# Scans on eight cores: two kinds of loads move from SyncE's queue to ScalarE's, and one addition from GpSimd to VectorE

## The chip, the cores and the metric

One Trainium2 chip, eight cores, each of which computes one image of a batch of eight with the same program and without talking to the others. A core has five engines with a queue of instructions each: TensorE (PE; its weight loads are listed as PEld), VectorE (DVE), ScalarE (ACT), GpSimd (POOL) and SyncE (SP), which only issues transfers. ScalarE's queue can issue transfers too; in the views such issues are listed as SPq and ACTq. The metric is the device time of the slowest core in microseconds.

## The reference

The kernel computes one block of a network: a group norm, a gated Toeplitz mixer with its residual, a second norm, and then four selective scans over the image, whose sum is normed, gated, projected and added to the input. The change touches the scans alone. What they compute, for each direction (rows, columns, and both of them backwards):

```
ys = _ssd_chunk_scan(xs_h, dt, A, Bs, Cs, R) + xs_h * Dmat
y = ys[:, :, 0] + ys[:, ::-1, 2] + unT(ys[:, :, 1]) + unT(ys[:, ::-1, 3])
```

Inside a chunk a scan has a part from the chunk itself (scores of C and B, weighted by exp of the sums of the rates between two positions, times x * dt), a part from the state that the chunks before it left, and the new state. `xs_h * Dmat` is the skip term.

## The kernel before

The image is 56 x 56 tokens of 384 channels in 12 heads. A chunk is one row or one column of 56 tokens. The four directions are two pairs: P = 0 walks columns, P = 1 rows, and each pair works forwards on partitions 0 to 55 and backwards on 64 to 119 at the same time. A unit is one chunk of one pair. There are 112 units, n = 0 to 111, with P = n % 2 and c = n // 2. Two chunks of both pairs are a batch (four units, 28 batches); eight units are a group (14 groups), for which the rates are loaded, summed and exponentiated together.

Since a pair goes from both ends, every position is visited twice. In the first half (c < 28) the result of a visit is stored to DRAM; in the second half (c >= 28) that first visit is loaded again and added. In the first half the skip term of all directions is added once instead, to the result of P = 0.

What each engine does for a unit, in the order written out by hand for it, with semaphores between the engines:

- TensorE (loop at L1626): `from_state`, `to_state`, `scores` of the next unit, two slices of `spans` for a later one, `sums` once a group, `turn` (transposes of B and C two units ahead), `within`. The spans go to two PSUM buffers, which ScalarE empties.
- ScalarE (L1687): two exponentials of spans (L1675), three copies of the transposed B and C (L1660 to L1662), which the scores of a later unit need; once a group the decays (L1669) and the copies of the rates (L1653).
- VectorE (L1753): the result of the unit before (L1745; L1747 and L1750 where a first visit is added in a second step, P = 1 in the second half), the fade of the part from the state (L1727), the next state (L1733), the weighted scores (L1718).
- GpSimd (L1534): `keep` (L1502), `step_in` (L1484) and `to_end` (L1493) of the next unit. In the first half it also multiplies the skip term for P = 0 (L1509) and adds it to the faded part (L1516); in the second half it adds the first visit for P = 0 (L1524). VectorE's result waits for these sums.
- SyncE issues every transfer, in one order (L1434 to L1462): rates (ten issues a group, L1390 and L1392), loads of x, B and C (twelve a batch, L1401 to L1406), in the second half first visits (six a batch, L1430 and L1432), then stores (six a batch, L1412 and L1414), which wait for the results of the batch.

Of the kernel before, what the change touches and what calls it, by code (L numbers as in the profile page):

```python
# [1240 lines left out]
def scans(nc, a, ident, span_masks, z_dram, u_dram, bc_dram, first_drams, y_drams, ahead):  # L1241
# [4 lines left out]
    with ExitStack() as ctx:  # L1246
# [25 lines left out]
        ds, skip = S.sb("ds", [128, NDIR, DI]), S.sb("skip", [128, DI])  # L1272
# [58 lines left out]
        def additions(n):  # L1331

            P, c = unit(n)
            return c + 1 if P == 0 else 0
# [13 lines left out]
        def wait_stored(eng, P, batch):  # L1348

            after(eng, stored[P][batch % 2], stores_ahead(batch) * 3 * 16)  # L1350
            if batch == MIDDLE + 2:
                eng.wait_ge(carried[P], 4 * 16)

# [25 lines left out]
        def _(sp):  # L1379
            there, back = slice(0, SIDE), slice(HALF, HALF + SIDE)  # L1380
            values = lambda k: slice(k * 2 * NS, (k + 1) * 2 * NS)

            def load_rates(g):

                after(sp, rates_ready, g - 1)
                for P in range(PAIRS):
                    image = u_dram[0].rearrange("(w h) c -> w h c", h=SIDE)[:, :, XW:UW]
                    c = g * CHUNKS
                    forwards = image[:, c:c + CHUNKS] if P == 0 else image[c:c + CHUNKS].rearrange("w h c -> h w c")
                    sp.dma_start(raw[g % 2][there, P], forwards).then_inc(rates_in[g % 2], 16)  # L1390
                    for j in range(CHUNKS):
                        sp.dma_start(raw[g % 2][back, P, j], chunk(u_dram[1], P, c + j, 1)[:, XW:UW]).then_inc(rates_in[g % 2], 16)  # L1392
# [30 lines left out]
            def load_first(P, batch):  # L1423

                s, c, twin = batch % 2, 2 * batch, NBATCH - 1 - batch
                sp.wait_ge(stored[P][twin % 2], (stores_ahead(twin) + 1) * 3 * 16)
                sp.wait_ge(first_blank, PAIRS * 2)
                if batch > MIDDLE + 2:
                    done(sp, y_ready, (c - 3) * PAIRS + P)
                sp.dma_start(first[P][s][there], two_chunks(first_drams[P], P, c)).then_inc(first_in[P][s], 16)  # L1430
                for j in range(2):
                    sp.dma_start(first[P][s][back, j], chunk(first_drams[P], P, c + j, 1)).then_inc(first_in[P][s], 16)  # L1432

            sp.wait_ge(raw_blank, 4)  # L1434
            load_rates(0)
            for P in range(PAIRS):
                load(P, 0)
            load_rates(1)
# [5 lines left out]
            for batch in range(NBATCH):  # L1444
                if batch % 2 == 0 and batch // 2 + 2 < NG:
                    load_rates(batch // 2 + 2)
# [5 lines left out]
                if MIDDLE + 1 < batch + 1 < NBATCH and batch > MIDDLE:  # L1452
                    for P in range(PAIRS):
                        load_first(P, batch + 1)
# [14 lines left out]
        def _(pool):  # L1469
# [34 lines left out]
            def skip_term(n):  # L1504
# [3 lines left out]
                after(pool, added[P], additions(n) - 1)  # L1508
                pool.tensor_tensor(skip[:], buffer(u, n)[:, 0:DI], ds[:, 0], ALU.mult).then_inc(skipped, 1)  # L1509

            def add_skip(n):

                P, c = unit(n)
                done(pool, toff_ready, n)
                pool.wait_ge(skipped, c + 1)
                pool.tensor_tensor(toff[P][:], toff[P][:], skip[:], ALU.add).then_inc(added[P], 1)  # L1516
# [17 lines left out]
            for n in range(UNITS):  # L1534
# [7 lines left out]
                elif P == 0:  # L1542
                    add_skip(n)
# [4 lines left out]
        def _(pe):  # L1548
# [52 lines left out]
            def within(n):  # L1601
# [38 lines left out]
        def _(act):  # L1640
# [3 lines left out]

            def take_rates(g):
# [31 lines left out]

            take_rates(0)
            decays(0)
# [381 lines left out]
```

## Time and profile before

| | us |
|---|---|
| median of 3 runs | 1139.46 (1136.17 to 1152.0) |
| the profiled execution, its own time | 1135.09 |
| its span on core 7, the slowest | 1133.3 |
| spans of the eight cores | 1114.3 to 1133.3 |
| TensorE busy | 944.1 (83%) |
| VectorE busy | 587.5 (52%) |
| GpSimd busy | 523.2 (46%) |
| ScalarE busy | 516.0 (46%) |
| SyncE's transfers (queue q1): packets, share of 16 engines | 151470, 49.2% |

The busy shares are of the whole program, whose stages have different limits. The scans take the stretch from about 601 us to 1053 us of the span. Times inside the trace are counted from the start of the span. A matmul's end is modelled, so a full TensorE row says that work was always in flight. Idle time in brackets behind a row is time that the engine waited just before it, with what ended the wait.

### The profile page before, as it was taken

Reading aid. Unit: us, or ns where it says so; the run is one execution under the profiler, and the core shown is the slowest. Engines: PE = TensorE matmul, PEld = TensorE weight load, DVE = VectorE, ACT = ScalarE, POOL = GpSimd, SP = SyncE. Lnnn points to the kernel's source line nnn. Section 1 sums busy time; section 2 is a strip of 40 time slices with the busy share of each in tenths; the row PEclk is TensorE's granted clock in tenths of the full one; section 3 lists DMA queues with packets and bytes.
Section 4 is the critical chain, followed back from the end, with each engine's and each line's share of the span. In section 5 each row is a group of like instructions: output and inputs, shape, how many; then the busy total and the mean of one; then the engine's idle time right before and its main releaser. Section 6 shows DMA issues by size and latency. Waiting matters only on the chain. (4 is left out here: it accounts for less than half of the span.)

```text
span 1133.3 us, 33756 instructions; the slowest of 8 cores (1114.3 to 1133.3 us)
## 1 busy us (share of the span) xinstructions
PE 944.1 (83%) x13774; PEld 817.9 (72%) x13774; DVE 587.5 (52%) x1004; ACT 516.0 (46%) x1125; POOL 523.2 (46%) x571
## 2 busy tenths in 40 slices
PE   2299996989896968999844999999899788898298
PEld 1277775989895955777743888888798778796176
DVE  1622221011135735888982566666567566677463
ACT  2144442434433315779853544444444334341385
POOL 2310000000005034764512999999968667688341
PEclk9999998889897978999986999999989889899599
DMA  9266687688705001243664654666645565552871
GB/s 179 79 176 190 183 199 170 224 212 204 204 2 160 1 9 65 77 152 115 187 190 115 160 136 133 163 163 174 181 109 144 161 171 142 156 165 88 198 193 49
DMA packets 152339, 163.68 MB, mean 144 GB/s; under 512 B 73801, under 2 KB 146089, under 8 KB 150122
## 3 DMA queue, kind: packets, MB, share of 16 engines
q1 hardware_dynamic: 151470, 149.31, 49.2%
q10 hardware_dynamic: 716, 12.21, 4.0%
q8 instruction: 110, 1.80, 0.7%
q14 instruction: 43, 0.35, 0.1%
HBM read 101.55 MB, written 66.46 MB: 148 GB/s over the span
## 5 line engine op out<-in xcount | busy, mean ns | idle before, releaser
L1675 ACT ACTIVATE sc_e<-sc_ps_diff 128x384 f32<-128x384 f32 x224 | 100.0, 503 | 220.3 <-PE sc_ps_diff L1574 219.8
L1613 PE MATMUL sc_ps_yd<-sc_xdt,sc_m 64*56 64x32 f32 x5376 | 167.3, 217 | 29.3 <-DVE sc_y L1745 24.8
L1613 PEld LDWEIGHTS sc_ps_yd<-sc_xdt,sc_m 64*56 64x56 f32 x5376 | 154.6, 132 | 45.0 <-issue 34.1
L1574 PE MATMUL sc_ps_diff<-sc_rates,kernel_span_masks 128*128 128x96 bf16 x2352 | 125.2, 211 | 3.6 <-ACT sc_e L1675 1.7
L1574 PEld LDWEIGHTS sc_ps_diff<-sc_rates,kernel_span_masks 128*128 128x128 bf16 x2352 | 108.7, 101 | 11.3 <-issue 3.2
L110 POOL TENSOR_TENSOR mo_gl<-space,mo_gh 96x1344 fp32r<-96x1344 f32 x1 | 4.4, 4393 | 229.0 <-ACT mo_gh L703 229.0
L1493 POOL TENSOR_TENSOR sc_xdd<-sc_xdt,sc_ecum 128x384 f32<-128x384 f32 x112 | 97.0, 866 | 16.0 <-issue 1.7
L1484 POOL TENSOR_TENSOR sc_xdt<-sc_u 128x384 f32<-128x384 f32 x112 | 94.4, 843 | 20.4 <-PE sc_ps_yd L1613 16.2
L1718 DVE TENSOR_TENSOR sc_m<-sc_e,sc_ps_misc 128x672 f32<-128x672 f32 x112 | 94.3, 842 | 16.0 <-PE sc_ps_misc L1582 16.0
L650 ACT COPY tp_o<-tp_ps_op 56x896 f32<-56x896 f32 x36 | 59.4, 1650 | 88.5 <-PE tp_ps_op L605 88.5
L1745 DVE TENSOR_TENSOR sc_y<-sc_ps_yd,sc_toff 128x384 f32<-128x384 f32 x84 | 46.8, 558 | 100.9 <-POOL sc_toff L1516 37.9
L1502 POOL TENSOR_TENSOR sc_kept<-sc_state,sc_ecum 128x384 f32<-128x384 f32 x112 | 94.0, 839 | 0.0
L660 DVE TENSOR_TENSOR space<-tp_ps_tp,space 96x448 f32<-96x448 f32 x42 | 23.1, 612 | 136.3 <-PE tp_ps_tp L615 136.2
L919 POOL TENSOR_TENSOR si_u<-si_u,si_part 128x448 f32<-128x448 f32 x56 | 66.4, 1187 | 49.8 <-ACT si_part L1004 44.3
L1591 PE MATMUL sc_ps_os<-sc_state,sc_bct 64*64 64x192 f32 x896 | 71.4, 354 | 1.5 <-DVE sc_state L1733 1.0
L605 PE MATMUL tp_ps_op<-ta_right,ta_left 112*56 112x56 f32 x576 | 56.4, 278 | 19.4 <-DMA ta_left<-gated_w 11.0
L605 PEld LDWEIGHTS tp_ps_op<-ta_right,ta_left 112*56 112x56 f32 x576 | 55.9, 190 | 19.9 <-DMA ta_left<-gated_w 11.3
L1727 DVE TENSOR_TENSOR sc_toff<-sc_ps_os,sc_ecum 128x384 f32<-128x384 f32 x112 | 61.7, 551 | 16.1 <-PE sc_ps_os L1598 15.8
L136 PE MATMUL pr_ps_qv<-mw_wh,pr_xh 128*112 128x384 f32 x168 | 59.7, 356 | 10.2 <-DVE pr_xh L110 8.3
L517 DVE TENSOR_TENSOR pr_xo<-pr_qv 112x576 f32<-112x576 f32 x28 | 21.2, 758 | 90.5 <-ACT pr_qv L552 79.9
L1107 DVE SCALAR_TENSOR_TENSOR si_ps_c<-space,sw_cw,si_ps_c 128x448 f32<-128x448 f32 x112 | 66.9, 679 | 1.0 <-PE si_ps_c L955 1.0
L1598 PE MATMUL sc_ps_os<-sc_xdd,sc_bz 64*64 64x192 f32 x896 | 65.9, 340 | 0.8 <-issue 0.3
(209 smaller groups left out, 2191.9 us busy)
## 6 DMA issues: line engine op xcount, KB each, us to landing
sc_u<-u SPq DMA_DIRECT2D x56, 178.5 KB
sc_u<-u SPq DMA_DIRECT2D x112, 89.2 KB
so_y<-y SPq DMA_DIRECT2D x28, 336.0 KB, 9.5
toeplitz<-tables SPq DMA_DIRECT2D x56, 126.0 KB
gated_w<-pr_xo SPq DMA_DIRECT2D x56, 126.0 KB
gated_h<-pr_xo SPq DMA_DIRECT2D x56, 126.0 KB
bc<-space SPq DMA_DIRECT2D x14, 448.0 KB
u<-space SPq DMA_DIRECT2D x14, 448.0 KB
```

The costliest lines, as they stand in the source:

```text
L605: ins = pe.matmul(op[at % 2][:, r // PER, r % PER * SIDE:(r % PER + 1) * SIDE], left[s][:, :, c], right[s][:, :, c], start=True, stop=True)
L919: pool.tensor_tensor(u[n % 2][:, 1], u[n % 2][:, 1], part[tap % NPART][:], ALU.add).then_inc(p_taps, 1)
L1107: ins = dve.scalar_tensor_tensor(out=out, in0=window(k, n, tap), scalar=weight(k, tap), in1=out, op0=ALU.mult, op1=ALU.add)
L1484: pool.tensor_tensor(heads(xdt[P][:]), heads(buffer(u, n)[:, 0:DI]), steps, ALU.mult).then_inc(xdt_ready[P], 1)
L1493: pool.tensor_tensor(xdd[P][:].rearrange("p t (h c) -> p t h c", h=HEADS), halves(xdt[P]), to_the_end, ALU.mult).then_inc(xdd_ready[P], 1)
L1502: pool.tensor_tensor(split(kept[P]), split(state[P]), whole, ALU.mult).then_inc(kept_ready[P], 1)
L1574: ins = pe.matmul(diff_ps[:, t % 2, at * GH:(at + 1) * GH], span_masks.spans(q), rates[g % 2][:, r].rearrange("p x h -> p (x h)"), start=( ...
L1591: ins = pe.matmul(off_ps[part(d), half], bct[n % AHEAD][part(half), 1 - half, part(d)], state[P][part(half), d], start=True, stop=True)
L1598: ins = pe.matmul(st_ps[part(half), d], buffer(bz, n)[part(d), 0], xdd[P][part(d), half], start=True, stop=True)
L1613: ins = pe.matmul(yd_ps[half * HALF:half * HALF + SIDE, cols], m_[P][rows, h], xdt[P][rows, cols], start=True, stop=True)
L1675: act.activation(e[g % 2][:, :, :, at.start:at.stop].rearrange("p x h q -> p (x h) q"), diff_ps[:, t % 2, 0:len(at) * GH].rearrange("p (q ...
L1718: dve.tensor_tensor(m_[P][:], e[n // GROUP % 2][:, n % GROUP], scored.unsqueeze(1).to_broadcast([128, HEADS, SIDE]), ALU.mult).then_inc(m_ ...
```

## The change

- Rates and first visits are issued by ScalarE instead of SyncE. Twenty issues for groups 0 and 1 stand ahead of ScalarE's first copy of rates, ten for group 2 behind it, ten for group 3 behind the second copy; in the loop, ten issues for group g + 4 follow the last unit of group g. First visits of the next batch follow the second unit of a batch.
- In the first half VectorE adds the skip term for P = 0, as a second addition behind its sum of the two parts. GpSimd still multiplies it, into one of two buffers. TensorE's next `within` waits for the first of the two additions.

```diff
-        ds, skip = S.sb("ds", [128, NDIR, DI]), S.sb("skip", [128, DI])
+        ds, skip = S.sb("ds", [128, NDIR, DI]), S.sb2("skip", [128, DI])
...
+        def adds_after(n):
+            P, c = unit(n)
+            return n >= 0 and (P == 0) == (c < SECOND)
...
@@ sync
-            sp.wait_ge(raw_blank, 4)
-            load_rates(0)
             for P in range(PAIRS):
                 load(P, 0)
-            load_rates(1)
...
             for batch in range(NBATCH):
-                if batch % 2 == 0 and batch // 2 + 2 < NG:
-                    load_rates(batch // 2 + 2)
...
-                if MIDDLE + 1 < batch + 1 < NBATCH and batch > MIDDLE:
-                    for P in range(PAIRS):
-                        load_first(P, batch + 1)
@@ gpsimd
-                after(pool, added[P], additions(n) - 1)
-                pool.tensor_tensor(skip[:], buffer(u, n)[:, 0:DI], ds[:, 0], ALU.mult).then_inc(skipped, 1)
-
-            def add_skip(n):
-                ...
-                pool.tensor_tensor(toff[P][:], toff[P][:], skip[:], ALU.add).then_inc(added[P], 1)
+                if c >= 2:
+                    done(pool, y_ready, n - 2 * PAIRS)
+                pool.tensor_tensor(skip[c % 2][:], buffer(u, n)[:, 0:DI], ds[:, 0], ALU.mult).then_inc(skipped, 1)
...
-                elif P == 0:
-                    add_skip(n)
@@ tensor
-                if (n - 1) % PAIRS and (n - 1) // PAIRS >= SECOND:
-                    pe.wait_ge(visited, (n - 1) // PAIRS + 1 - SECOND)
+                if adds_after(n - 1):
+                    pe.wait_ge(visited, visits(n - 1))
@@ scalar
+            def load_rates(g):
+                after(act, rates_ready, g - 1)
+                ...
+                    act.dma_start(raw[g % 2][there, P], forwards).then_inc(rates_in[g % 2], 16)
+                    for j in range(CHUNKS):
+                        act.dma_start(raw[g % 2][back, P, j], ...).then_inc(rates_in[g % 2], 16)
+
+            def load_first(P, batch):
+                ...
+                act.dma_start(first[P][s][there], ...).then_inc(first_in[P][s], 16)
+                for j in range(2):
+                    act.dma_start(first[P][s][back, j], ...).then_inc(first_in[P][s], 16)
...
+            act.wait_ge(raw_blank, 4)
+            load_rates(0)
+            load_rates(1)
             take_rates(0)
+            load_rates(2)
             decays(0)
...
             take_rates(1)
+            load_rates(3)
...
+                if n % GROUP == GROUP - 1 and g + 4 < NG:
+                    load_rates(g + 4)
+                batch = n // (2 * PAIRS)
+                if n % (2 * PAIRS) == 1 and MIDDLE < batch < NBATCH - 1:
+                    for P in range(PAIRS):
+                        load_first(P, batch + 1)
@@ vector
+                if adds_after(n):
+                    dve.tensor_tensor(mine, yd_ps[:, 0:DI], toff[P][:], ALU.add).then_inc(visited, 1)
+                    if P == 0:
+                        dve.wait_ge(skipped, c + 1)
+                        more = skip[c % 2][:]
+                    else:
+                        wait_first(dve, P, c // 2)
+                        more = first[P][c // 2 % 2][:, c % 2]
+                    dve.wait_ge(visited, visits(n))
+                    dve.tensor_tensor(mine, mine, more, ALU.add).then_inc(y_ready[P], 1)
+                else:
+                    dve.tensor_tensor(mine, yd_ps[:, 0:DI], toff[P][:], ALU.add).then_inc(y_ready[P], 1)
```

How the order moves, at three places. In the rows `x4` is that many issues or operations in a row; `sc_raw<-u` are rates, `sc_u<-u` and `sc_bz<-bc` the loads, `sc_first<-first` first visits, `y<-sc_y` stores.

SyncE, one batch of the second half and the start of the next, before:

```order
L1401 DMA sc_u<-u 56x2x408
L1403 DMA sc_u<-u 56x408 x2
L1404 DMA sc_bz<-bc 56x2x128
L1406 DMA sc_bz<-bc 56x128 x2
L1430 DMA sc_first<-first 56x768
L1432 DMA sc_first<-first 56x384 x2
L1430 DMA sc_first<-first 56x2x384
L1432 DMA sc_first<-first 56x384 x2
L1412 DMA y<-sc_y 56x768
L1414 DMA y<-sc_y 56x384 x2
L1390 DMA sc_raw<-u 56x4x72
L1392 DMA sc_raw<-u 56x72 x4
```

and now:

```order
L1400 DMA sc_u<-u 56x2x408
L1402 DMA sc_u<-u 56x408 x2
L1403 DMA sc_bz<-bc 56x2x128
L1405 DMA sc_bz<-bc 56x128 x2
L1411 DMA y<-sc_y 56x768
L1413 DMA y<-sc_y 56x384 x2
L1411 DMA y<-sc_y 56x2x384
L1413 DMA y<-sc_y 56x384 x2
```

Only loads and stores are left on it.

ScalarE, the end of a group's last unit and the unit behind it, now (before, the four rows of transfers are not there and the rest is the same):

```order
L1655 COPY sc_bct<-sc_ps_misc 64x128
L1656 COPY sc_bct<-sc_ps_misc 64x64
L1624 DMA sc_raw<-u 56x4x72
L1626 DMA sc_raw<-u 56x72 x4
L1624 DMA sc_raw<-u 56x4x72
L1626 DMA sc_raw<-u 56x72 x4
L1669 ACTIVATE sc_e<-sc_ps_diff 128x96x4
L1669 ACTIVATE sc_e<-sc_ps_diff 128x96x3
L1654 COPY sc_bct<-sc_ps_misc 128x128
L1655 COPY sc_bct<-sc_ps_misc 64x128
L1656 COPY sc_bct<-sc_ps_misc 64x64
```

The ten issues stand between the copies of one unit and the exponentials of the next.

ScalarE, the start of the scans, before:

```order
L1642 ACTIVATE sc_e<-kernel_ident 128x1
L1653 COPY sc_rates<-sc_raw 128x4x12 x6
L1669 ACTIVATE sc_ecum<-sc_ps_cum 128x384
L1675 ACTIVATE sc_e<-sc_ps_diff 128x96x4
L1675 ACTIVATE sc_e<-sc_ps_diff 128x96x3
```

and now (ahead of the copy the pair of rows stands four times, behind it twice; each is shown once):

```order
L1614 ACTIVATE sc_e<-kernel_ident 128x1
L1624 DMA sc_raw<-u 56x4x72
L1626 DMA sc_raw<-u 56x72 x4
...
L1647 COPY sc_rates<-sc_raw 128x4x12 x6
L1624 DMA sc_raw<-u 56x4x72
L1626 DMA sc_raw<-u 56x72 x4
...
L1663 ACTIVATE sc_ecum<-sc_ps_cum 128x384
L1669 ACTIVATE sc_e<-sc_ps_diff 128x96x4
```

Twenty issues now stand ahead of the first copy and ten between it and the decays.

## Rows read from the trace of the kernel before

**Rows 1.** Line L1727, the fade: duration ns, first and last start, shape.
```profile
L1727 DVE TENSOR_TENSOR sc_toff<-sc_ps_os,sc_ecum x112: 543/548/559, 628.8 to 1045.2; 128x384 f32<-128x384 f32 x112
```

**Rows 2.** Timeline of VectorE, middle of the scans: start us, us, engine, line, operation.
```profile
832.52 0.56 DVE L1727 TENSOR_TENSOR sc_toff<-sc_ps_os,sc_ecum 128x384 f32<-128x384 f32 x1 [0.21 <-PE sc_ps_os L1598]
```

**Rows 3.** Windows: length, then PE, PEld, DVE, ACT, POOL busy, clock, DMA share, GB/s.
```profile
820.00:830.00 10.00, 8.48 (x144) 7.91 (x144) 4.34 (x8) 2.79 (x12) 5.91 (x7) 0.66 0.47 136
850.00:860.00 10.00, 8.76 (x244) 7.87 (x243) 7.32 (x13) 5.27 (x21) 9.33 (x11) 1.00 0.65 181
931.31:938.37 7.06, 7.06 (x197) 6.60 (x195) 5.29 (x11) 3.70 (x11) 6.01 (x8) 1.00 0.42 106
938.37:944.91 6.54, 6.54 (x185) 6.09 (x183) 5.28 (x11) 2.89 (x10) 6.00 (x8) 1.00 0.49 124
```

**Rows 4.** Waits in the scans, then SyncE's from 832.5 to 990: total us, times, longest.
```profile
DVE sc_y L1745 <- POOL sc_toff L1516: 37.9, 25, 1.9
...
POOL sc_toff L1524 <- DMA sc_first<-first: 29.5, 8, 8.0
...
SPq L1412 <- DVE sc_y L1750: 2.1, 2, 1.3
```

**Rows 5.** Timeline of SyncE's queue: three blocks of ten issues, and what follows each.
```profile
602.30 0.31 SPq L1390 DMA_DIRECT2D sc_raw<-u  x1
...
606.89 0.42 SPq L1401 DMA_DIRECT2D sc_u<-u  x1
...
612.75 0.42 SPq L1390 DMA_DIRECT2D sc_raw<-u  x1
...
618.52 0.41 SPq L1439 DMA_DIRECT2D sc_ds<-ds  x1
...
867.45 0.43 SPq L1390 DMA_DIRECT2D sc_raw<-u  x1
...
874.44 0.42 SPq L1401 DMA_DIRECT2D sc_u<-u  x1
```

**Rows 6.** Timeline of GpSimd, first half: the skip term's addition and the next operation.
```profile
715.35 1.00 POOL L1516 TENSOR_TENSOR sc_toff<-sc_toff,sc_skip 128x384 f32<-128x384 f32 x1
716.30 0.84 POOL L1502 TENSOR_TENSOR sc_kept<-sc_state,sc_ecum 128x384 f32<-128x384 f32 x1
```

**Rows 7.** Timeline of TensorE: two stops, in the brackets behind the row.
```profile
821.52 0.50 PE L1613 MATMUL sc_ps_yd<-sc_xdt,sc_m 64*56 64x32 f32 x13 [2.67 <-issue]
...
852.16 1.38 PE L1613 MATMUL sc_ps_yd<-sc_xdt,sc_m 64*56 64x32 f32 x46 [1.24 <-DVE sc_y L1745]
```

**Rows 8.** Timeline of one undisturbed unit, 937.55 to 940.82: scores, exponentials, transposes, copies.
```profile
937.55 0.27 PE L1582 MATMUL sc_ps_misc<-sc_bct 64*64 64x56 f32 x4
...
938.48 0.85 ACT L1675 ACTIVATE sc_e<-sc_ps_diff 128x384 f32<-128x384 f32 x2 [1.49 <-PE sc_ps_diff L1574]
...
938.66 0.29 PE L1556 MATMUL sc_ps_misc<-kernel_ident,sc_bz 128*128 128x128 f32 x1
...
939.77 0.20 ACT L1662 COPY sc_bct<-sc_ps_misc 64x64 f32<-64x64 f32 x1
...
940.82 0.27 PE L1582 MATMUL sc_ps_misc<-sc_bct 64*64 64x56 f32 x4
```

**Rows 9.** Timeline of ScalarE and its queue in the Toeplitz stage.
```profile
218.03 1.65 ACT L650 COPY tp_o<-tp_ps_op 56x896 f32<-56x896 f32 x1 [1.45 <-PE tp_ps_op L605]
218.04 0.34 ACTq L638 DMA_DIRECT2D ta_left<-gated_w  x1
...
218.41 0.66 ACTq L639 DMA_DIRECT2D ta_right<-tables  x1
```

**Rows 10.** Timeline at the start of the scans: decays, second copy of rates, unit 0's spans.
```profile
610.64 0.49 ACT L1669 ACTIVATE sc_ecum<-sc_ps_cum 128x384 f32<-128x384 f32 x1 [1.30 <-PE sc_ps_cum L1563]
...
624.36 0.89 ACT L1653 COPY sc_rates<-sc_raw 128x48 bf16<-128x48 bf16 x6
...
628.67 1.07 PE L1574 MATMUL sc_ps_diff<-sc_rates,kernel_span_masks 128*128 128x96 bf16 x21
```

More of the change, by code:

```diff
@@ L1333, in additions, with visits @@
             P, c = unit(n)
-            return c + 1 if P == 0 else 0
+            return c + 1 - SECOND if P == 0 and c >= SECOND else 0
+        def adds_after(n):
+            P, c = unit(n)
+            return n >= 0 and (P == 0) == (c < SECOND)
+        def visits(n):
+            return len([k for k in range(n + 1) if adds_after(k)])
         def stores_ahead(batch):
@@ L1352, in wait_stored @@
                 eng.wait_ge(carried[P], 4 * 16)
+        there, back = slice(0, SIDE), slice(HALF, HALF + SIDE)
         def positions(t):
@@ L1421, in carry @@
                 sp.dma_start(theirs[there, 1 - j], mine[back, j]).then_inc(carried[P], 16)
[L1423 to L1432, printed above, removed]
-            sp.wait_ge(raw_blank, 4)
-            load_rates(0)
             for P in range(PAIRS):
                 load(P, 0)
-            load_rates(1)
             sp.dma_start(ds[:], a["ds"][0].partition_broadcast(128)).then_inc(ds_in, 16)
@@ L1643, in _ @@
             act.wait_ge(warm, 1)
+            def load_rates(g):
+                after(act, rates_ready, g - 1)
+                for P in range(PAIRS):
+                    image = u_dram[0].rearrange("(w h) c -> w h c", h=SIDE)[:, :, XW:UW]
+                    c = g * CHUNKS
+                    forwards = image[:, c:c + CHUNKS] if P == 0 else image[c:c + CHUNKS].rearrange("w h c -> h w c")
+                    act.dma_start(raw[g % 2][there, P], forwards).then_inc(rates_in[g % 2], 16)
+                    for j in range(CHUNKS):
+                        act.dma_start(raw[g % 2][back, P, j], chunk(u_dram[1], P, c + j, 1)[:, XW:UW]).then_inc(rates_in[g % 2], 16)
+            def load_first(P, batch):
+                s, c, twin = batch % 2, 2 * batch, NBATCH - 1 - batch
+                act.wait_ge(stored[P][twin % 2], (stores_ahead(twin) + 1) * 3 * 16)
+                act.wait_ge(first_blank, PAIRS * 2)
+                if batch > MIDDLE + 2:
+                    done(act, y_ready, (c - 3) * PAIRS + P)
+                act.dma_start(first[P][s][there], two_chunks(first_drams[P], P, c)).then_inc(first_in[P][s], 16)
+                for j in range(2):
+                    act.dma_start(first[P][s][back, j], chunk(first_drams[P], P, c + j, 1)).then_inc(first_in[P][s], 16)
             def take_rates(g):
@@ L1696, in _ @@
                     take_rates(g + 2)
+                if n % GROUP == GROUP - 1 and g + 4 < NG:
+                    load_rates(g + 4)
+                batch = n // (2 * PAIRS)
+                if n % (2 * PAIRS) == 1 and MIDDLE < batch < NBATCH - 1:
+                    for P in range(PAIRS):
+                        load_first(P, batch + 1)
         @block.vector
```

19 lines of the change are left out of this document (removed).

## The prediction

> **What bounds the kernel now.** I read the views in this order: time of each stage, the waits inside the scans, then the order of instructions in one unit. All numbers are of core 7, the slowest. The change touches the scans alone, so everything before and after them is taken as it is.
>
> The scans' loop runs from the first fade at 628.8 us to the last at 1045.2 [rows 1], 416.4 us for 112 units, and its middle lies at 832.52 [rows 2]: 203.7 us for the first 56 units, 212.7 for the other 55 steps. What could it be? The windows over two undisturbed pairs of units [rows 3] show TensorE busy for all of 6.54 us, and for 7.06 in the pair that also holds the sums (0.52 more, once in four pairs). So TensorE's own pace is 3.27 us a unit, and the floor of the loop is 111 x 3.27 + 13 x 0.52 = 369.8 us. Above it lie 46.6 us: 203.7 - (56 x 3.27 + 7 x 0.52 = 186.8) = 16.9 in the first half, 29.7 in the second.
>
> In the **second half** the waits name the cause [rows 4]: GpSimd waited 29.5 us for first visits to land, in eight waits of up to 8.0. SyncE itself waits little between 832.5 and 990, 2.1 us for VectorE's results at most [rows 4], because it is issuing: the ten issues for the rates began at 867.45 and the next load at 874.44 [rows 5]. Eight units need 10 issues for rates, 24 for loads, 12 for first visits, 12 for stores: 58. At the price of an undisturbed block, 4.59 us for ten [rows 5], that is 26.6 us, as much as TensorE's 8 x 3.27 + 0.52 = 26.7; with the slower blocks (5.77, 6.99) it is more. SyncE's queue is the bound there.
>
> In the **first half** VectorE waited 37.9 us, 25 times, for GpSimd's addition of the skip term [rows 4]. GpSimd spends 0.95 us on it (715.35 to the next start at 716.30 [rows 6]), once a pair, as the eighth operation of about 0.87; the second half's seven take 6.00 of 6.54 us [rows 3].
>
> **The change, part by part.**
>
> *GpSimd loses the addition.* 28 times 0.95 us. It is left with seven operations a pair, what it has in the second half, where it keeps up with 6.54. The added buffer for the skip term frees it of the old wait. *VectorE gains the same addition,* split into two operations, as it already has it for the other direction in the second half: there 5.28 of 6.54 us are busy [rows 3]. TensorE's next products wait for the first of the two, not for the second. Its new wait, for the multiplied skip term, has the next unit's fade queued behind it; GpSimd multiplies that term right behind the unit before, so it should be there. I cost this at nothing; the cover is VectorE's 1.26 us of idle time a pair, without which each pair would pay the length of the addition. The first half then falls to TensorE's pace, but for one stop that has another cause: 2.67 us in which nothing shown was waited for, and a granted clock of 0.66 in the ten us around its end, 3.4 us more [rows 3, 7]. I keep these 6.1.
>
> *SyncE loses 22 of 58 issues.* 36 remain for 26.7 us, some 17 to 25 us by the same blocks, so it is no bound. All of the excess of the second half can go. Gain so far: 46.6 - 6.1 = 40.5 us.
>
> *ScalarE gains them.* This is the term that decides. In a unit, counted from the start of TensorE's scores at 937.55 [rows 8], the exponentials start at 0.93, the transposes end at 1.40 and the last copy ends at 2.42; the next scores, at 3.27, need those copies. From the first exponential to the last copy ScalarE needs 1.49 us if it runs without waiting. When the ten issues for rates come behind unit 7 of a group, the following unit's exponentials wait for them. Where does the burst start? The row of the Toeplitz stage shows an issue that begins 0.01 us after the copy ahead of it, while that copy runs for 1.65 [rows 9]; so an issue waits for what the copies wait for, not for their end. I take 1.5 (bounds 1.4, the end of the transposes, and 2.2, the last copy).
>
> How long is it? No row has ten issues on ScalarE's queue. Its own pairs cost 0.34 and 0.66 us [rows 9], SyncE's blocks of the very same transfers 4.59, 5.77 and 6.99. I take 5.2, the middle of the first two, which are blocks on a queue not yet crowded; 3.7 (ten of 0.37) and 7.0 are the ends. Then the copies of the following unit end at 1.5 + 5.2 + 1.49 = 8.2, and the scores that need them were due at 6.54: TensorE stops for 1.65 us (0.95 at a block of 4.6, over 4 at 7.0). What such a stop does to the clock is bounded by two rows: after 1.24 us without work the clock stayed at full, after 2.67 it fell to its lower level, half speed, and took 3.4 us [rows 3, 7]. 1.65 is nearer to the first; I take 0.5 us. Ten bursts lie inside the loop (groups 0 to 9): 10 x 2.15 = 21.5 us.
>
> *First visits on ScalarE:* six issues, 2.8 us, thirteen times, behind the second unit of a batch. 1.5 + 2.8 = 4.3, and the next exponentials start at 3.27 + 0.93 = 4.2: 0.1 us each, 1 in all (nothing to 18 at the ends). Those for the next batch's first unit are out at 2.9 and are needed three units on, at 9.8 or later.
>
> *The start.* Twenty issues now stand ahead of the first copy of rates, ten more ahead of the first exponentials. 602.3 + 10.4 + 0.9 for the copies + 5.2 = 618.8, where the decays began at 610.64 [rows 10]: 8.2 us late. The fourth block, behind the second copy of rates (which ended at 625.25), puts the seventeenth exponential at 625.25 + 8.2 + 5.2 = 638.7; TensorE's spans of unit 0 need it, and start at 639.2 where it was 628.67. The start costs 10.5 us (4.5 to 18 at the ends). SyncE's loads now come 4.6 us sooner, which nothing at the start waits for.
>
> **Sum:** 46.6 - 6.1 - 21.5 - 1 - 10.5 = 7.5 us gained. The profiled execution took 1135.1 us, so 1127.6; the median of the three runs shown is 1139.5, the lowest 1136.2, so I name 1130. Two per cent is 22.8 us, and less than that a measurement of this kernel may not tell from nothing.
>
> A rule of the Trainium skill speaks against the change: DMA: Bandwidth & Descriptors, section Issuing engines are not separate DMA queues, says that issuing from several engines saves only the sequencer's time to initiate, usually small next to the transfer. The trace does not agree that it is small here: the blocks of [rows 5] take SyncE's whole stretch. By the rule the second half would keep its stops, which is the third rival below.
>
> **Rivals.**
>
> 1. *The burst is cheap.* ScalarE's queue holds few transfers, and its issues cost 0.37 as the first of the pair did, start to start [rows 9]. A block of 3.7 ends at 1.4 + 3.7 + 1.49 = 6.6, and TensorE does not stop; the start costs 4.5. 46.6 - 6.1 - 4.5 - 1 = 35 gained: 1100. At 4.6 a block the gain is 46.6 - 6.1 - 9.5 - 8.1 = 23. So faster by over 2% means blocks of 4.6 or less. For it: the first ten issues of the scans were at that price. Against it: the second issue of the pair took 0.66. 28%.
>
> 2. *Slower: the two queues hold each other up.* The second issue of the pair on ScalarE's queue took 0.66 [rows 9]. If that is the price, a block is about 7.0 (as SyncE's worst), TensorE stops for 1.5 + 7.0 + 1.49 - 6.54 = 3.5 us and the clock falls each time, 1.7 more: 52 us. First visits (4.2 a burst) cost 0.7 each, 9; the start 18. 46.6 - 6.1 - 52 - 9 - 18 = 38 lost: 1173. Break-even is a block of about 5.5, two per cent slower one of about 6.5. 13%. The Trainium skill, Perfetto Trace Analysis, section DMA Instruction — HWDGE, has the descriptor generator locked by one sequencer at a time, which would make this case; the first issue of that pair, 0.34 us, as short as SyncE's shortest (0.31 at 602.30), speaks against it.
>
> 3. *The transfers, not their issue, are late in the second half.* Then only the first half gains, 16.9 - 6.1 = 10.8, the start costs 10.5 and seven bursts 15: 15 lost, 1150. Against it: the stops stand where SyncE was busy with rates. 9%.
>
> The forecast has 50%.
>
> **The numbers.** 1130 is the likeliest case. Its own range, with blocks of 4.7 to 5.7, is about 1118 to 1143. The range for all, 1104 to 1153, takes in most of the first rival and the third, and leaves out the second and the far end of the first. Faster by over 2%: the first rival and a little of the forecast, 0.31. Slower by over 2%: the second rival and a little of the third, 0.14. The rest, 0.55, is within 2%.
>
> **What would show it.** In the profile after: in the first half no wait of VectorE for GpSimd's sum, and fades 3.27 us apart between bursts; GpSimd's waits for first visits gone; SyncE idle between batches. The burst would show as ten rows on ScalarE's queue, with a stop of TensorE ahead of its scores two units later, once in eight units, for ten groups, and the first fade about 10 us later in the stage. The forecast is wrong if a block is under 4.6 or over 5.7 us, if the burst starts only behind the last copy, or if GpSimd still waits for first visits.

## The result and the profile after

The change made the kernel slower: 1148.5 us (median of 8 runs, 1141.24 to 1161.82) against 1137.56 for before (median of 8), a ratio of 1.0113, 95% interval 1.0090 to 1.0135. The forecast was a gain of 7.5 us; the medians are 10.9 us apart the other way. 1148.5 lies inside the range for all cases, 1104 to 1153, but outside that of the forecast's own case, 1118 to 1143. In some executions the cores of one die show a lower granted clock and the time is some per cent longer; all medians from here on leave those out, and the changed kernel's is then 1147.8. The profiled execution took 1141.24 us; its slowest core is now core 0.

The page after, first its span and busy times:

```profile
span 1139.5 us, 33731 instructions; the slowest of 8 cores (1124.2 to 1139.5 us)
...
PE 941.5 (83%) x13774; PEld 819.3 (72%) x13774; DVE 605.5 (53%) x1032; ACT 515.9 (45%) x1125; POOL 502.0 (44%) x543
```

GpSimd lost 21 us of work and VectorE gained 18, as meant; TensorE has the same work. The fade, now at L1732, in the form of [rows 1]:

```profile
L1732 DVE TENSOR_TENSOR sc_toff<-sc_ps_os,sc_ecum x112: 543/549/559, 633.6 to 1052.6; 128x384 f32<-128x384 f32 x112
```

Windows of the same core after, columns as in [rows 3]: an undisturbed pair of units, three pairs with a burst of ten issues in them, then both halves of the loop.

```profile
765.72:772.27 6.55, 6.55 (x183) 6.09 (x183) 5.29 (x9) 2.89 (x10) 5.61 (x8) 1.00 0.24 72
663.74:673.01 9.27, 7.48 (x194) 6.64 (x193) 5.38 (x10) 3.67 (x11) 6.42 (x8) 1.00 0.61 163
754.47:765.72 11.25, 8.67 (x194) 7.84 (x193) 5.38 (x9) 3.80 (x11) 6.40 (x8) 0.85 0.74 200
846.79:860.56 13.77, 10.45 (x193) 9.38 (x192) 5.37 (x9) 3.80 (x11) 6.41 (x9) 0.69 0.58 150
633.63:846.79 213.16, 196.87 (x5128) 180.56 (x5127) 148.47 (x252) 95.29 (x331) 165.74 (x193) 0.96 0.50 137
846.79:1052.60 205.81, 187.19 (x4849) 168.14 (x4848) 145.15 (x247) 83.67 (x292) 165.17 (x193) 0.97 0.55 148
```

Between bursts a pair of the first half takes 6.55 us, TensorE's own pace, where [rows 1, 2] gave 203.7 us for 28 pairs, 7.3 each. But the pair with a burst takes 9.3 to 13.8 instead of 7.06. One burst, of ScalarE, its queue and TensorE:

```profile
781.78 0.27 PE L1554 MATMUL sc_ps_misc<-sc_bct 64*64 64x56 f32 x4
...
782.71 0.79 ACT L1669 ACTIVATE sc_e<-sc_ps_diff 128x384 f32<-128x384 f32 x2 [0.85 <-PE sc_ps_diff L1546]
783.24 0.33 ACTq L1624 DMA_DIRECT2D sc_raw<-u  x1
783.40 0.26 ACT L1654 COPY sc_bct<-sc_ps_misc 128x128 f32<-128x128 f32 x1
783.60 0.68 ACTq L1626 DMA_DIRECT2D sc_raw<-u  x1
...
784.31 1.39 ACTq L1626 DMA_DIRECT2D sc_raw<-u  x3
...
785.73 0.43 ACTq L1624 DMA_DIRECT2D sc_raw<-u  x1
786.19 3.09 ACTq L1626 DMA_DIRECT2D sc_raw<-u  x4
789.39 0.95 ACT L1669 ACTIVATE sc_e<-sc_ps_diff 128x384 f32<-128x384 f32 x2 [5.23 <-issue]
...
790.73 0.20 ACT L1656 COPY sc_bct<-sc_ps_misc 64x64 f32<-64x64 f32 x1
...
790.99 0.47 PE L1554 MATMUL sc_ps_misc<-sc_bct 64*64 64x56 f32 x4 [2.49 <-ACT sc_bct L1656]
```

The mechanism is the one forecast. The burst starts 1.46 us after the scores at 781.78 and ends at 789.28; exponentials and copies follow, and TensorE stops 2.49 us for the last of them. The block took 6.05 us where 5.2 was assumed. Waits in the scans after (core 0), to be read against [rows 4] (core 7):

```profile
ACT sc_e L1669 <- issue: 47.9, 10, 6.1
...
PE sc_ps_misc L1554 <- ACT sc_bct L1656: 19.5, 14, 3.3
...
POOL sc_toff L1498 <- DMA sc_first<-sc_y: 1.5, 1, 1.5
```

ScalarE's waits for "issue" stand behind its blocks of transfers, and TensorE's waits for the copies are their price. The old waits are gone: 37.9 us for GpSimd's sum, 29.5 for first visits. What is left of the latter is 1.5 us for the rows that are carried over in the middle.

The start after, ScalarE with its queue, then TensorE:

```profile
599.23 0.33 ACTq L1624 DMA_DIRECT2D sc_raw<-u  x1
...
607.00 2.59 ACTq L1626 DMA_DIRECT2D sc_raw<-u  x4
609.63 0.89 ACT L1647 COPY sc_rates<-sc_raw 128x48 bf16<-128x48 bf16 x6 [10.44 <-issue]
...
615.92 0.49 ACT L1663 ACTIVATE sc_ecum<-sc_ps_cum 128x384 f32<-128x384 f32 x1 [5.39 <-issue]
...
634.77 0.79 ACT L1669 ACTIVATE sc_e<-sc_ps_diff 128x384 f32<-128x384 f32 x2 [4.66 <-issue]
```

```profile
635.41 1.05 PE L1546 MATMUL sc_ps_diff<-sc_rates,kernel_span_masks 128*128 128x96 bf16 x21 [1.72 <-ACT sc_e L1669]
```

Twenty issues hold ScalarE for 10.44 us, then ten for 5.39 and ten for 4.66, and TensorE's spans of unit 0 wait for the last of these.

Means over the eight cores of the profiled executions, in us (start: from VectorE's first operation of the scans to the first fade; first half: from there to the 57th fade; second half: from the 57th to the last):

| | start | first half | second half |
|---|---|---|---|
| before | 26.0 | 202.4 | 210.1 |
| after | 34.2 | 213.2 (first pair 12.4, before 7.9) | 203.9 |

### The profile page after: what moved, and what is told of

Read it like the earlier page. It is cut to its first block and busy times, and to the rows that moved or that the text cites. A ratio compares the mean times of both kernels' runs of the same rounds, so it can differ in the third digit from the quotient of the medians.

```text
span 1139.5 us, 33731 instructions; the slowest of 8 cores (1124.2 to 1139.5 us)
## 1 busy us (share of the span) xinstructions
PE 941.5 (83%) x13774; PEld 819.3 (72%) x13774; DVE 605.5 (53%) x1032; ACT 515.9 (45%) x1125; POOL 502.0 (44%) x543
## 5 line engine op out<-in xcount | busy, mean ns | idle before, releaser
L1585 PE MATMUL sc_ps_yd<-sc_xdt,sc_m 64*56 64x32 f32 x5376 | 163.6, 215 | 8.2 <-issue 4.8
L1585 PEld LDWEIGHTS sc_ps_yd<-sc_xdt,sc_m 64*56 64x56 f32 x5376 | 150.6, 129 | 22.9 <-issue 10.4
L1546 PE MATMUL sc_ps_diff<-sc_rates,kernel_span_masks 128*128 128x96 bf16 x2352 | 128.9, 214 | 12.7 <-ACT sc_e L1669 6.8
L1546 PEld LDWEIGHTS sc_ps_diff<-sc_rates,kernel_span_masks 128*128 128x128 bf16 x2352 | 111.6, 102 | 21.6 <-issue 11.8
L1473 POOL TENSOR_TENSOR sc_xdd<-sc_xdt,sc_ecum 128x384 f32<-128x384 f32 x112 | 101.6, 907 | 26.0 <-ACT sc_ecum L1663 11.3
L1732 DVE TENSOR_TENSOR sc_toff<-sc_ps_os,sc_ecum 128x384 f32<-128x384 f32 x112 | 61.7, 551 | 14.8 <-PE sc_ps_os L1570 14.7
L154 PE MATMUL si_ps_t<-sw_wxh,si_uh 128*112 128x256 f32 (+1 forms) x168 | 55.6, 331 | 11.7 <-DVE si_ul L110 10.5
```

The lines of the kernel that those rows point to most:

```text
L1473: pool.tensor_tensor(xdd[P][:].rearrange("p t (h c) -> p t h c", h=HEADS), halves(xdt[P]), to_the_end, ALU.mult).then_inc(xdd_ready[P], 1)
L1546: ins = pe.matmul(diff_ps[:, t % 2, at * GH:(at + 1) * GH], span_masks.spans(q), rates[g % 2][:, r].rearrange("p x h -> p (x h)"), start=( ...
L1585: ins = pe.matmul(yd_ps[half * HALF:half * HALF + SIDE, cols], m_[P][rows, h], xdt[P][rows, cols], start=True, stop=True)
```

## The experiments

Theory A: the loss is ScalarE's time. Blocks of ten issues stop TensorE and drop its clock, and the start is late. Theory B: transfers on ScalarE's queue cost something wherever they stand. Theory C: VectorE's second addition costs time. Theory D comes with the last two runs. All edits are to the changed kernel unless said otherwise, and are shown in part. The results in one table; each ratio is to before, run beside it on the same chip, the rest are means over the eight cores of one execution as above. The chips differ little: before has a median of 1134.1 to 1135.4 us on the four of them.

| kernel | median us | ratio, 95% interval | start | first half | second half |
|---|---|---|---|---|---|
| skip_only | 1132.0 | 0.998 (0.995 to 1.002) | 26.1 | 198.3 | 214.6 |
| rates_act | 1148.0 | 1.012 (1.007 to 1.017) | 34.0 | 212.9 | 204.5 |
| first_act | 1117.0 | 0.984 (0.980 to 0.988) | 26.1 | 197.1 | 197.2 |
| spread2 | 1121.6 | 0.989 (0.984 to 0.994) | 34.1 | 194.9 | 198.1 |
| start_sp | 1136.2 | 1.001 (0.998 to 1.003) | 25.6 | 212.1 | 204.1 |
| burst7 | 1127.3 | 0.993 (0.991 to 0.996) | 34.1 | 200.1 | 198.8 |
| spread_start | 1108.8 | 0.978 (0.974 to 0.982) | 25.8 | 190.2 | 200.3 |
| spread_all | 1103.2 | 0.971 (0.967 to 0.975) | 25.8 | 190.2 | 194.7 |
| **first_sp** | **1094.3** | **0.965 (0.963 to 0.967)** | 25.7 | 191.0 | 187.2 |
| skip_pool | 1105.8 | 0.974 (0.972 to 0.977) | 25.5 | 198.0 | 188.5 |
| extra_act | 1110.6 | 0.979 (0.974 to 0.984) | 25.8 | 204.5 | 186.5 |
| extra_sp | 1119.3 | 0.988 (0.982 to 0.993) | 26.5 | 204.3 | 190.7 |

### skip_only: the addition on VectorE alone

The kernel before with the change's additions, and no transfer moved:

```diff
-                elif P == 0:                              # @@ gpsimd
-                    add_skip(n)
+                if adds_after(n):                         # @@ vector
+                    dve.tensor_tensor(mine, yd_ps[:, 0:DI], toff[P][:], ALU.add).then_inc(visited, 1)
+                    ...
+                    dve.tensor_tensor(mine, mine, more, ALU.add).then_inc(y_ready[P], 1)
```

> VectorE adds the skip term, and all transfers stay on SyncE's queue as before. Theory A (what cost the time after the change is the bursts of ten issues on ScalarE: a stop of TensorE of about 2.2 us and a clock fall of 1.7 us each): the first half falls from about 203 us to 193, the start and the second half stay, 1127 us. Theory C (VectorE's second addition is what cost time in the first half): the first half stays at 203 us or grows, 1137 us or more. If SyncE's 46 issues per eight units in the first half are already too many, 1133 us.

Windows of both halves on its core 3, and two waits of the second:

```profile
627.50:822.40 194.90, 189.89 (x5129) 176.30 (x5128) 147.90 (x253) 93.93 (x329) 167.09 (x195) 0.99 0.57 156
822.40:1042.80 220.40, 190.98 (x4849) 173.79 (x4848) 144.04 (x248) 83.72 (x292) 166.15 (x193) 0.93 0.50 142
```

```profile
POOL sc_toff L1528 <- DMA sc_first<-first: 27.9, 6, 6.4
PE sc_ps_yd L1615 <- DVE sc_y L1757: 27.7, 11, 5.1
```

Six cores have a first half of 192 to 197 us, as theory A says; the other two (208 and 209) ran 70 us of it and more at a granted clock of 0.81, 7.60 us a pair, with TensorE at work throughout. Theory C falls. But the whole gained nothing that the interval shows: the second half, still waiting for first visits, grew by 4.5 us. Over the eight cores TensorE's stops behind `sc_y`, the result that waits for first visits, grew there from 19.5 to 22.5 us a core. Why a sooner first half makes the second longer while SyncE is its bound was not tested.

### rates_act, first_act: which of the two kinds of transfer

rates_act has first visits back on SyncE's queue, first_act all rates (start and loop):

```diff
# rates_act
-            def load_first(P, batch):        # @@ scalar
+            def load_first(P, batch):        # @@ sync, where it was before
# first_act
-            def load_rates(g):               # @@ scalar
+            def load_rates(g):               # @@ sync, where it was before
```

> The changed kernel with first visits back on SyncE's queue; rates stay on ScalarE's. Theory A: start and ten bursts are untouched, so the first half stays at 213 us and the start 8 us late. The second half shows what first visits on ScalarE cost it: 1148 us if nothing, 1138 us if their thirteen bursts cost the 9 us that it lies above four rate bursts over TensorE's floor. If SyncE, with 48 issues per eight units, falls behind again: 1155 us.

> The changed kernel with all rates back on SyncE's queue, where they were; first visits stay on ScalarE's and VectorE adds the skip term. Theory A: no start cost, no bursts of ten; first half 193 us, second half 183 us of TensorE's own pace and some 10 of small stops, so 1112 us. Theory B (transfers on ScalarE's queue cost wherever they stand, six as ten): second half as after the change, 204 us, so 1123 us. If SyncE with 46 issues per eight units is the bound in both halves: 1130 us.

Rates are the loss. Without them on ScalarE's queue the kernel is 1.6% faster than before (5 us above theory A's number), with them alone 1.2% slower. In rates_act the second half is undisturbed between bursts, and the bursts cost more than in the changed kernel. Its core 3, a pair between bursts, a pair with one, and the stop in that one:

```profile
913.57:927.05 13.48, 9.39 (x197) 8.48 (x195) 5.38 (x10) 3.79 (x11) 6.04 (x8) 0.75 0.68 189
927.05:933.59 6.54, 6.54 (x184) 6.08 (x182) 5.19 (x10) 2.89 (x10) 6.00 (x8) 1.00 0.22 63
```

```profile
920.29 0.47 PE L1568 MATMUL sc_ps_misc<-sc_bct 64*64 64x56 f32 x4 [4.09 <-ACT sc_bct L1659]
```

Its blocks of ten in the second half average 6.38 us over the eight cores (5.70 in the changed kernel). So first visits on ScalarE looked free here, and that was misleading, as first_sp shows below.

### spread2 and burst7: the same issues in other portions

spread2 puts two issues behind each of five units; burst7 seven behind the last of a group and three behind the second of the next.

```diff
-                if n % GROUP == GROUP - 1 and g + 4 < NG:
-                    load_rates(g + 4)
+                at, g4 = (n + 1) % GROUP, (n + 1) // GROUP + 3
+                if 4 <= g4 < NG and at < 5:                               # spread2
+                    load_rates(g4, range(2 * at, min(2 * at + 2, PAIRS * (1 + CHUNKS))))
+                if 4 <= g4 < NG and at in (0, 2):                         # burst7
+                    load_rates(g4, range(7) if at == 0 else range(7, 10))
```

> The changed kernel, but the ten issues of rates in the loop stand two behind each of five units and not ten behind one; the start and first visits stay. Theory A: two issues (1.1 us) fit between the copies' wait and the next exponentials, so ten stops with their clock falls go, 39 us, less some 4 of what is left: 1113 us, the first fade still 8 us late. Theory B (the issues cost what they cost wherever they stand): 1148 us.

> The changed kernel, but in the loop seven issues of rates stand behind one unit and three behind the unit after the next. Theory A (an issue costs only what lies beyond 3.55 us a block, and the clock falls only where TensorE stops for more than about 1.7 us): a block of seven is 3.9 us, TensorE stops for 0.4, the clock stays, so 1121 + 10 x 0.4 = 1125 us. If each issue costs its share wherever it stands (seven tenths of the 27 us between ten in one block and two in each of five): 1140 us.

Both go theory A's way, though spread2 stays 8 us above its number and burst7 2. spread2, core 4, three units:

```profile
696.46 0.27 PE L1554 MATMUL sc_ps_misc<-sc_bct 64*64 64x56 f32 x4
...
697.90 0.31 ACTq L1628 DMA_DIRECT2D sc_raw<-u  x1
...
698.24 1.92 ACTq L1628 DMA_DIRECT2D sc_raw<-u  x1
...
699.73 0.27 PE L1554 MATMUL sc_ps_misc<-sc_bct 64*64 64x56 f32 x4
...
701.19 0.31 ACTq L1628 DMA_DIRECT2D sc_raw<-u  x1
...
701.53 0.42 ACTq L1628 DMA_DIRECT2D sc_raw<-u  x1
...
703.01 0.27 PE L1554 MATMUL sc_ps_misc<-sc_bct 64*64 64x56 f32 x4
```

The scores stay 3.27 and 3.28 us apart, even over an issue of 1.92 us: all of it fits beside the copies and ahead of the next exponentials. The ten bursts were worth 26 us of the kernel (1147.8 to 1121.6). In burst7 the stops ahead of scores in the first half add up to 2.2 us a core, 0.4 a burst, where 0.4 was expected; the largest are 1.48 us on core 0 and this one on core 2:

```profile
671.47 0.32 PE L1554 MATMUL sc_ps_misc<-sc_bct 64*64 64x56 f32 x4 [1.40 <-ACT sc_bct L1658]
```

The window over that pair (666.93 to 675.61) has a granted clock of 1.00. The 1.7 us of that expectation is no bound for the clock, as the part on the prediction shows. Issues do not cost by number here. They cost what reaches beyond ScalarE's slack.

### start_sp and spread_start: the start

The rates of groups 0 to 3 are issued by SyncE as before; the loop is that of the changed kernel (start_sp) or of spread2 (spread_start).

```diff
-            act.wait_ge(raw_blank, 4)
-            load_rates(0)
-            load_rates(1)
             take_rates(0)
-            load_rates(2)
...
```

> The changed kernel with the rates of groups 0 to 3 back on SyncE's queue; the ten bursts in the loop stay on ScalarE. If the start is a term of its own (first fade 8 us late, first pair of units 10.5 us and not 7.1): 1148 - 11 = 1137 us, with the first half's bursts unchanged. If the late start is caught up later anyway: 1148 us.

> Rates two behind each of five units on ScalarE's queue, and those of groups 0 to 3 back on SyncE's. Theory A: both terms go, 1121 - 11 = 1110 us, faster than every kernel so far. If the start is caught up later: 1121 us.

Both at the number. The start is a term of 12 to 13 us (1147.8 to 1136.2, 1121.6 to 1108.8), and it adds to the bursts. spread_start's first half, 190.2 us, is 3.4 above TensorE's floor of 186.8.

### spread_all and first_sp: first visits

spread_all is spread_start with three first visits behind a batch's second unit and three behind its third. first_sp is spread_start with all first visits back on SyncE's queue.

```diff
# spread_all
-                if n % (2 * PAIRS) == 1 and MIDDLE < batch < NBATCH - 1:
-                    for P in range(PAIRS):
-                        load_first(P, batch + 1)
+                P = n % (2 * PAIRS) - 1
+                if P in range(PAIRS) and MIDDLE < batch < NBATCH - 1:
+                    load_first(P, batch + 1)
# first_sp: load_first in @@ sync, as before
```

> As the kernel with both terms taken away, and of the six first visits three stand behind the second unit of a batch and three behind the third. If blocks of six (3.0 us) still cost the second half its small stops ahead of scores and spans, 0.3 and 0.6 us each: 5 us less, 1105 us. If not: 1110 us, the same as without.

> Rates two behind each of five units on ScalarE's queue, those of groups 0 to 3 on SyncE's, and first visits back on SyncE's, where they were. SyncE has 48 of 58 issues per eight units left in the second half, 24 us of 26.7 at 0.5 us each. If its issuing is a bound only near that sum, as the prediction has it: 1110 us or less, no first visit late. If GpSimd still waits for first visits because they stand behind loads and stores on the queue: second half 210 us again, 1117 us or more.

first_sp is the fastest, 3.5% under before, and better than either expectation. First visits on ScalarE's queue had cost 14.5 us (1108.8 to 1094.3), of which threes instead of sixes give back 5.6. Its core 3, both halves, and the waits for first visits:

```profile
625.83:817.20 191.37, 188.44 (x5125) 174.54 (x5125) 148.28 (x252) 93.94 (x329) 170.20 (x199) 1.00 0.60 165
817.20:1005.80 188.60, 180.77 (x4851) 164.48 (x4849) 146.42 (x247) 83.18 (x292) 165.58 (x193) 0.99 0.58 163
```

```profile
POOL sc_toff L1528 <- DMA sc_first<-first: 6.7, 6, 1.7
```

With 48 of its 58 issues left, SyncE keeps up: 6.7 us of waits for first visits, against 29.5 in [rows 4].

What did the other 9 us consist of? In the changed kernel's second half TensorE stops inside groups of matmuls, where no semaphore stands. One such row:

```profile
927.59 1.16 PE L1585 MATMUL sc_ps_yd<-sc_xdt,sc_m 64*56 64x32 f32 x37 [1.94 <-issue]
```

Over the eight cores the changed kernel has 32 such stops of over 0.5 us in the scans' loop, and each ends 2.3 to 2.8 us after a packet of the queue that the page lists as `q8 instruction` starts; such packets start only once in 5.2 us on average, 80 a core in the loop. So what TensorE waits for there are, by all appearance, its next instructions. The Trainium skill, Runtime: NRT & Kernel Launch, section Instruction fetch mechanics, says that an engine fetches its next block of instructions with transfers of its own, at a cost that is "mostly hidden". By this reading these stops, 1.94 us in the row above, show where it is not. Inside `within` those of over 0.2 us add up, from the 57th to the 104th fade, to 2.1 to 5.8 us a core in all eight kernels with first visits on ScalarE's queue, and to 0.1 to 0.7 in the six with them on SyncE's. The busy share of the transfer engines in 13 us of the second half, about a batch, in tenths and forty slices, the changed kernel (core 0) and then first_sp (core 3):

```profile
DMA  3658977889689999999886401630020000000787
```

```profile
DMA  7725687968698668647689689875676882544325
```

With first visits on the second queue the bytes come in a rush and a pause. The two windows do not hold the same bytes (1.82 and 2.50 MB, the second with issues of rates), so the measure is the whole stretch from the 57th to the 104th fade: over the eight cores the engines are more than 85% busy in 25% of its half-microseconds in the changed kernel, 14% in first_sp.

### skip_pool: the best transfers without VectorE's addition

spread_all, with GpSimd adding the skip term from one buffer, as before.

```diff
+                elif P == 0:                              # @@ gpsimd
+                    add_skip(n)
-            return n >= 0 and (P == 0) == (c < SECOND)    # adds_after
+            return n >= 0 and P == 1 and c >= SECOND
```

> The kernel with all transfers spread (rates in twos, first visits in threes, the start on SyncE's queue), but GpSimd adds the skip term as before. If the addition on VectorE is a term of its own: the first half 10 to 14 us longer, 1115 us, with VectorE waiting for GpSimd's sum again. If SyncE's lighter queue alone had done it: 1103 us.

VectorE waits for GpSimd's sum again:

```profile
DVE sc_y L1777 <- POOL sc_toff L1512: 44.1, 28, 1.9
```

and the first half is 7.8 us longer, where 10 to 14 was expected, but the second is 6.2 shorter, and the kernel is only 2.6 us behind spread_all, with overlapping intervals: 1105.8, nearer to the 1103 of the other case than to 1115. As in skip_only, part of what the first half gains comes back in the second. The traces say where: in spread_all's second half TensorE stands idle for 10.2 us a core (gaps of over 0.15 us) and loses 3.0 more to a lowered clock, in skip_pool's 6.9 and 0.2, in first_sp's 6.1 and 0.2. No run tells why. It also limits what first_sp showed: skip_pool has first visits on ScalarE's queue too, its transfer engines are over 85% busy in 24% of the half-microseconds, and its second half is only 1.3 us above first_sp's. So the second queue has no fixed price.

### extra_act and extra_sp: the same rush in the first half

Theory D: large transfers on a second queue make TensorE stop inside its groups. first_sp with transfers of the size of first visits added to the first half, on ScalarE's queue or on SyncE's (`eng` in the cut below).

```diff
+            def extra(P, batch):        # three issues into the unused buffers of first visits
+                ...
+                eng.dma_start(first[P][s][there], two_chunks(u_dram[0], P, c)[:, :, 0:DI])...
+                for j in range(2):
+                    eng.dma_start(first[P][s][back, j], chunk(u_dram[1], P, c + j, 1)[:, 0:DI])...
```

> The fastest kernel so far (rates in twos on ScalarE's queue, first visits on SyncE's), with transfers of the size of first visits added to the first half, six a batch for batches 1 to 12, in threes on ScalarE's queue; what they load is never used. Theory D (a second queue with large transfers makes TensorE stop inside groups of matmuls, waiting for nothing that is shown): the first half gets such stops, 3 to 6 us in all, and is 5 to 9 us longer than the 191 us without, 1102 us. If ScalarE's time for the issues is all that counts, threes fit beside the copies: 1095 us.

> The same added transfers in the first half, but on SyncE's queue, where they stand in line with loads and stores (48 issues per eight units). Theory D: no stops inside groups, first half 191 to 194 us, 1095 us. If the bytes count, whichever queue carries them: as on ScalarE's queue, 1102 us.

Theory D fell: the first half is 204.5 and 204.3 us, so the queue makes no difference there, and both are 13 us above first_sp, more than either expectation. The kernels are 1110.6 us (two runs) and 1119.3 (three); part of that gap is extra_sp's second half, 190.7 instead of 186.5, in which nothing was added. The first half on core 0 of first_sp, extra_act and extra_sp:

```profile
624.00:816.90 192.90, 189.37 (x5126) 174.78 (x5127) 148.35 (x252) 94.05 (x329) 170.49 (x199) 1.00 0.60 164
```

```profile
615.30:819.20 203.90, 194.27 (x5125) 179.63 (x5125) 148.09 (x252) 94.22 (x329) 168.37 (x196) 0.97 0.71 196
```

```profile
620.70:824.50 203.80, 193.64 (x5128) 179.39 (x5128) 148.07 (x253) 94.19 (x329) 168.62 (x197) 0.97 0.70 195
```

In both, the stops inside groups of matmuls grow from 1.4 us a core to 8 or 9. Between these three kernels they go with how full the transfer engines are (a share of 0.60 becomes 0.7; over 85% busy in 19% of the half-microseconds, then 38% in extra_act and 34% in extra_sp), whichever queue carries the bytes. The share alone does not decide: skip_only's first half has 4.3 us of such stops a core at a mean share of 0.56, over 85% busy in 20%. For the second half this leaves: the bytes are the same on either queue, but on two queues they bunch. That the bunching is what delays the instructions there is argued from these shares and was not tried by itself.

## Why the prediction was wrong, point by point

The step that failed is the price of the issues on ScalarE. The order of events was right, but three sizes were too small: the length of a block of ten (5.2 us forecast, 5.66 measured), what a stop of TensorE costs in clock (0.5 us forecast, about 1.6 measured) and what first visits cost (1 us forecast, 13.1 measured where the bursts were gone). By means over eight cores the scans took 438.5 us before and 451.3 after, 12.8 lost, where 7.5 of gain was forecast:

| term | forecast | measured |
|---|---|---|
| start, with the first pair | +10.5 | 8.2 + 4.5 = +12.7 |
| rest of the first half | 203.7 to 205.8: +2.1 | 10.8 - 4.5 = +6.3 |
| second half | 212.7 to 192.6: -20.1 | 210.1 to 203.9: -6.2 |

- **What bounds the kernel before: right.** The first half without GpSimd's addition runs at TensorE's pace, and the second half follows once ten of 58 issues leave SyncE (first_sp, 187.2 us; the floor is 183.0). That rules out the third rival, transfers late by themselves. The 6.1 us that the sum kept for a stop of another cause were too much: all of spread_start's first half is 3.4 us above the floor. The rule of the Trainium skill that the prediction set beside it (DMA: Bandwidth & Descriptors, Issuing engines are not separate DMA queues) is half borne out: the added transfers cost the same on either queue (204.5 and 204.3 us), as transfers on shared engines would, but the time to initiate is not small here, since ten issues fewer on SyncE are worth 22.9 us of the second half (210.1 to 187.2), and 27.4 against skip_only, from which first_sp differs in the loop's rates alone.
- **The addition on VectorE at nothing: right in the first half,** 7.8 us there between skip_pool and spread_all. That most of it returns in the second half (6.2) was not foreseen.
- **Start of the burst, 1.5 us after the scores: right** (1.46).
- **Length of the burst, 5.2 us: wrong.** The changed kernel's 80 blocks in the loop average 5.66 us. The price lay in the trace of before: SyncE's 96 blocks of the very same ten issues in the loop, over eight cores, also average 5.66, and on core 7 5.90. The step took "the middle of the first two" as the ones on an uncrowded queue and left the rest out. ScalarE's queue gave the issues no cheaper price (median 0.45 us, SyncE's 0.42).
- **The clock, 0.5 us a stop: wrong.** By the prediction's own sum a block of 5.66 stops TensorE for 2.1 us. Between start_sp and spread_start, which differ in the bursts alone, the first half differs by 21.9 us, 3.65 a burst and not 2.15; in start_sp its six stops average 2.09 us, and 1.64 more are lost to the clock in the 8 us behind each block. On core 0 of the changed kernel the clock stayed at 1.00 over the pair with a stop of 1.68 and was 0.85 over the pair with one of 2.58, 1.71 us lost. But the length of one stop does not decide, so the choice of the nearer of two rows was no method. On core 4 the clock fell to half, its lower level, right behind a stop of 1.56; on core 7 it stayed at full behind one of 2.10. Both stops, core 4 first:

```profile
669.05 0.35 PE L1554 MATMUL sc_ps_misc<-sc_bct 64*64 64x56 f32 x4 [1.56 <-ACT sc_bct L1656]
...
661.49 0.33 PE L1554 MATMUL sc_ps_misc<-sc_bct 64*64 64x56 f32 x4 [2.10 <-ACT sc_bct L1656]
```

and a window behind the first and one from the start of the second, the clock third from the end of the row:

```profile
669.22:672.63 3.41, 3.41 (x45) 3.10 (x44) 0.85 (x1) 1.24 (x3) 1.40 (x2) 0.50 0.75 201
...
659.39:690.00 30.61, 27.05 (x732) 24.82 (x732) 22.66 (x39) 14.20 (x50) 25.37 (x31) 1.00 0.48 130
```

- **The break-even of 5.5 us a block: near the measured 5.66 by luck.** With 5.66 and 0.5 us of clock the prediction's terms still sum to about 1 us gained (40.5 - 26.1 - 1 - 12.3 for bursts, first visits and start; an estimate); the loss needs the clock as well.
- **First visits, 1 us: the largest miss.** Nothing but ScalarE's time was asked of them. Where no bursts stand beside them they cost 13.1 us of the second half (200.3 in spread_start, 187.2 in first_sp). Partly these are blocks of six (spread_all takes back 5.6); 7.5 more go with the transfers on a second queue, though skip_pool, with the same transfers, is only 1.3 above first_sp.
- **The two do not add.** Second half 203.9 with rates in tens and first visits on ScalarE, 204.5 with the tens alone, 200.3 with first visits alone, 187.2 with neither. Where TensorE is already stopped for one, the other is hidden: the bursts at 909.94 and 940.79 lie beside stops of 0.88 and 1.15 us inside `within`, and the scores behind them wait 0.45 us and not at all. Part of it is that ScalarE's blocks are longer with the tens alone (last bullet).
- **The start: right in mechanism,** 1 to 2 us too small: 10.5 forecast, 11.6 in start_sp and 12.8 in spread_start.
- **Second rival, the queues hold each other up:** not as put. An issue on ScalarE's queue does not take 0.66 us but 0.54 on average, one on SyncE's before 0.52. But where SyncE had first visits to issue as well (rates_act, second half), ScalarE's blocks grew to 6.38.

## What to carry to other kernels

Take the price of a moved operation from all of its rows before the move, and not from the ones that look undisturbed: the kernel will meet them as they come. An in-order engine that computes has slack of a certain length per step, and issues on it cost nothing that showed here as long as a portion fitted into that, two instead of ten; beyond that point they were paid for twice here, as a stop and as a slower clock after it. When a transfer is moved to a second queue, ask what its bytes will then run beside, and not only who issues it.

## What the runs showed of the hardware

- A single transfer issue on ScalarE's queue took 1.92 us in spread2 at 698.24, beside neighbours of 0.31 and 0.42. Over the changed kernel 77 of 800 issues in the loop took over 0.8 us, on SyncE before 105 of 960.
- In these rows an issue does not wait for the engine to finish what stands ahead of it. The block at 783.24 starts while the second exponential still runs (two from 782.71, 0.79 us), although the three copies ahead of it in the program, from 783.40, have yet to begin.
- TensorE's instructions seem to arrive with packets of their own: 32 of 32 stops inside groups end 2.3 to 2.8 us after such a packet starts. With the transfer engines at a share of 0.7 instead of 0.6 in the first half, the stops that go with them grew from 1.4 us to 8 or 9.
